# Row maxima from pairs of key columns: half of the pair comes as a difference, added back after a Relu

## The edit

For a pair of query tiles the 512 unmasked keys are no longer scored one by one. The projection also makes differences of keys, key k minus key k+256, and splits them into three bf16 parts like the keys (VectorE, ScalarE and GpSimd, once for each batch); they are stored behind the keys in the scratch and loaded with them, so a row of keys is 1,280 columns instead of 1,024. A "diff" piece holds the scores of two query tiles with the 256 differences, and ScalarE writes its Relu to SBUF (`above`, two buffers). A "left" piece holds the scores of the same two tiles with keys 256 to 511; VectorE adds `above` to it and takes the maximum in one instruction of 256 columns per tile. Since max(a, b) = b + Relu(a - b), the result is the same maximum. In the loop, three of four pairs of tiles go this way (the heads of index 1 keep plain reductions for tiles 4 and 5); before the loop all do. Two matmuls of 256 columns replace one of 512, and the number of ring pieces stays the same. GpSimd's four instructions for the weights of the shared expert, which stood at the end of quad 0, are put into quads 1 to 4, one in each.

```diff
+PAIRED = (((7, 6), (5, 4)), ((7, 6),))
+
+def head_pieces(j, paired):
+    masked = [("masked", 2 * j + g, tuple((q, k0, w) for q, k0, w, _ in bank))
+              for bank in HEAD_BANKS if bank[0][3] for g in range(2)]
+    alone = [q for q in range(CG, TB) if q not in sum(paired, ())]
+    others = masked + [("plain", 2 * j + g, ((q, 0, CH),)) for q in alone for g in range(2)]
+    out = []
+    for t, rows in enumerate(paired):
+        inner = others[len(others) * t // len(paired):len(others) * (t + 1) // len(paired)]
+        out += [("diff", 2 * j + g, rows) for g in range(2)] + inner[:2]
+        out += [("left", 2 * j + g, rows) for g in range(2)] + inner[2:]
+    return out
...
 def piece_cost(kind, what):
-    return sum(w + 70 for _, _, w in what)
+    if kind == "diff":
+        return 0
+    return 2 * (DW + 70) if kind == "left" else sum(w + 70 for _, _, w in what)
...
         def ring_taken(eng, x):
             if x >= 0:
-                eng.wait_ge(s_shift_free if x in SHIFTS else s_ring_free, TAKEN[x] + 1)
+                eng.wait_ge({"shift": s_shift_free, "diff": s_above}.get(RING_PIECES[x][1], s_ring_free), TAKEN[x] + 1)
...
# GpSimd
+                if n % 2 == 0:
+                    pool.wait_ge(s_kd_mid, b + 1)
+                    nc.gpsimd.tensor_tensor(qk_parts[:, b % 2, 1, 2, S:KW], kd[:, b % 2, 1, :], qk_parts[:, b % 2, 1, 1, S:KW],
+                                            ALU.subtract).then_inc(s_kd_low, 1)
...
                 for s, (c, k, q0) in enumerate(STEPS):
+                    if s == CG and 1 <= n <= 1 + len(IC):
+                        shared_weights(n - 1)
...
-                if isinstance(i, int) and n == 0:
-                    shared_weights()
...
# ScalarE
+                if u == 0:
+                    act.wait_ge(s_kd, b + 1)
+                    nc.scalar.activation(qk_parts[:, b % 2, 1, 0, S:KW], kd[:, b % 2, 0, :], ACT.Copy).then_inc(s_kd_hi, 1)
...
+            def keep_above(x):
+                t = TAKEN[x]
+                if t >= 2:
+                    ring_taken(act, left_of(BY_ACT["diff"][t - 2]))
+                ring_written(act, x)
+                nc.scalar.activation(above[:, t % 2, :], ps[:, ring_bank(x), :], ACT.Relu).then_inc(s_above, 1)
...
+                        for x in RING_AT[n]:
+                            if x in BY_ACT["diff"] and (s, h) == (RING_PIECES[x][0] // SLOTS, min(RING_PIECES[x][0] % SLOTS, 1)):
+                                keep_above(x)
...
# VectorE
+                if u == 0:
+                    if b >= 2:
+                        dve.wait_ge(s_kd_low, b - 1)
+                    dve.wait_ge(s_sum, n * 2 + 2)
+                    V.tensor_tensor(kd[:, b % 2, 0, :], ra[1][:, 0:DW], ra[1][:, DW:CH], ALU.subtract).then_inc(s_kd, 1)
...
+                    elif kind == "left":
+                        t = TAKEN[RING_INDEX["diff", n, h, what]]
+                        dve.wait_ge(s_above, t + 1)
+                        for k, q in enumerate(what):
+                            cols = slice(k * DW, (k + 1) * DW)
+                            last = V.tensor_tensor_reduce(out=junk[:, bank - 5, cols], in0=ps[:, bank, cols],
+                                                          in1=above[:, t % 2, cols], scale=1.0, scalar=LOW, op0=ALU.add,
+                                                          op1=ALU.max, accum_out=leftmax[m][:, row, q - CG:q - CG + 1])
                     else:
                         q = what[0][0]
                         last = V.reduce_max(leftmax[m][:, row, q - CG:q - CG + 1], ps[:, bank, :], AX.X)
...
# TensorE
+                    parts = what
+                    if kind in ("diff", "left"):
+                        parts = tuple((q, S if kind == "diff" else DW, DW) for q in what)
+                    last = row_scores(m, bank, h, parts)
```

More of the change, by code:

```diff
@@ L49 @@
 CG = CH // T
+DW = CH // 2
+KW = S + DW
 TOP = 2
@@ L88 @@
 RING = 3
-def head_pieces(j):
-    order = [("masked" if bank[0][3] else "plain", tuple((q, k0, w) for q, k0, w, _ in bank)) for bank in HEAD_BANKS]
-    return [(kind, 2 * j + g, what) for kind, what in order for g in range(2)]
+PAIRED = (((7, 6), (5, 4)), ((7, 6),))
[10 more added lines that the diff above has]
+    return out
 def piece_cost(kind, what):
-    return sum(w + 70 for _, _, w in what)
+    if kind == "diff":
+        return 0
+    return 2 * (DW + 70) if kind == "left" else sum(w + 70 for _, _, w in what)
 def quad_pieces(n):
-    near = [("max", n + 1) + x for x in head_pieces(1)] if n + 1 < NQ else []
-    far = [("max", n + 2) + x for x in head_pieces(0)] if n + 2 < NQ else []
-    whole = sum(piece_cost(k, w) for j in range(HC) for k, _, w in head_pieces(j))
+    near = [("max", n + 1) + x for x in head_pieces(1, PAIRED[1])] if n + 1 < NQ else []
+    far = [("max", n + 2) + x for x in head_pieces(0, PAIRED[0])] if n + 2 < NQ else []
+    whole = sum(piece_cost(k, w) for j in range(HC) for k, _, w in head_pieces(j, PAIRED[j]))
     slots, total = [], 0
@@ L141, in first_pieces @@
 def first_pieces():
-    out = [(None, kind, 0, h, what) for j in range(HC) for kind, h, what in head_pieces(j)]
+    out = [(None, kind, 0, h, what) for j in range(HC) for kind, h, what in head_pieces(j, PAIRED[0])]
     out.append((None, "shift", 0, None, None))
-    return out + [(None, kind, 1, h, what) for kind, h, what in head_pieces(0)]
+    return out + [(None, kind, 1, h, what) for kind, h, what in head_pieces(0, PAIRED[0])]
 RING_PIECES, RING_AT = [], {}
@@ L151 @@
 RING_INDEX = {e[1:]: x for x, e in enumerate(RING_PIECES)}
-SHIFTS = [x for x, e in enumerate(RING_PIECES) if e[1] == "shift"]
-TAKEN = {x: (SHIFTS.index(x) if x in SHIFTS else x - sum(y < x for y in SHIFTS)) for x in range(len(RING_PIECES))}
-SHIFT_STEP = {RING_PIECES[x][2]: RING_PIECES[x][0] // SLOTS for x in SHIFTS if RING_PIECES[x][0] is not None}
+BY_ACT = {kind: [x for x, e in enumerate(RING_PIECES) if e[1] == kind] for kind in ("shift", "diff")}
+BY_DVE = [x for x, e in enumerate(RING_PIECES) if e[1] not in BY_ACT]
+TAKEN = {x: t for which in (BY_DVE, *BY_ACT.values()) for t, x in enumerate(which)}
+SHIFT_STEP = {RING_PIECES[x][2]: RING_PIECES[x][0] // SLOTS for x in BY_ACT["shift"] if RING_PIECES[x][0] is not None}
 LAST_MAX = {n: max(x for x, e in enumerate(RING_PIECES) if e[2] == n and e[3] is not None) for n in range(NQ)}
@@ L162, in adaln_block @@
     qs_d = nc.dram_tensor("q_parts_scratch", [NQ, NP, DK * HQ, S], BF16, kind="Internal").ap()
-    ks_d = nc.dram_tensor("k_parts_scratch", [NQ, NP, DK * HQ, S], BF16, kind="Internal").ap()
+    ks_d = nc.dram_tensor("k_parts_scratch", [NQ, NP, DK * HQ, KW], BF16, kind="Internal").ap()
     slot_d = nc.dram_tensor("slot_rows_scratch", [ST * T, RW], F32, kind="Internal").ap()
@@ L213, in adaln_block @@
             qa[m] = sb(f"qa{m}", [128, HC * S], BF16, at=att)
-            ka[m] = sb(f"ka{m}", [128, HC * S], BF16, at=att)
-        sb("spare", [T, 12 * CH - T], at=att)
+            ka[m] = sb(f"ka{m}", [128, HC * KW], BF16, at=att)
+        above = sb("above", [T, 2, CH], at=att)
+        kd = sb("kd", [128, 2, 2, DW], at=att)
+        sb("spare", [T, 12 * CH - T - 2 * CH - 4 * DW - 3 * HC * DW // 2], at=att)
         v4 = [sb(f"v4_{m}", [T, TB, HQ, VW], at=att) for m in range(3)]
@@ L237, in adaln_block @@
         rot = sb("rot", [128, 2, 2, 2, CH], at=pre)
-        qk_parts = sb("qk_parts", [128, 2, 2, NP, S], BF16, at=pre)
+        qk_parts = sb("qk_parts", [128, 2, 2, NP, KW], BF16, at=pre)
         pre.close()
@@ L343, in adaln_block @@
         s_shift_free = sem("s_shift_free")
+        s_above = sem("s_above")
+        s_kd = sem("s_kd")
+        s_kd_hi = sem("s_kd_hi")
+        s_kd_rest = sem("s_kd_rest")
+        s_kd_mid = sem("s_kd_mid")
+        s_kd_low = sem("s_kd_low")
         s_mrest = sem("s_mrest")
@@ L486, in _ @@
                     sp.dma_start(ka[m][g * HG + KR:(g + 1) * HG, :], ones_d.bitcast(BF16)).then_inc(s_ones, 16)
-                    sp.dma_start(qa[m][g * HG + KR:g * HG + KS, :], ones_d[0:KS - KR, :].bitcast(BF16)).then_inc(s_ones, 16)
+                    sp.dma_start(qa[m][g * HG + KR:g * HG + KS, :], ones_d[0:KS - KR, 0:HC * S // 2].bitcast(BF16)).then_inc(s_ones, 16)
             def spill(b):
@@ L493, in spill @@
                         sp.wait_ge(cut, (b * 2 + 1) * 2 + w + 1)
+                        if w:
+                            sp.wait_ge((s_kd_hi, s_kd_mid, s_kd_low)[p], b + 1)
                         at = NP - 1 - p if w else p
                         dst = scr[b * NG:(b + 1) * NG, at, :, :].rearrange("g r s -> r g s")
-                        sp.dma_start(dst, qk_parts[:, b % 2, w, p, :]).then_inc(s_spill[b % 2], 16)
+                        sp.dma_start(dst, qk_parts[:, b % 2, w, p, 0:KW if w else S]).then_inc(s_spill[b % 2], 16)
             def load_quad(i, r):
@@ L507, in load_quad @@
                         dst_q = qa[m][at:at + rows_in, :].rearrange("r (j s) -> r j s", j=HC)
```

(52 more changed lines are left out.)

## What the kernel has to compute

```python
Q = _rope(split_heads(x @ W_q.T), pos)
K = _rope(split_heads(x @ W_k.T), pos)
score = jnp.einsum('bnqd,bnkd->bnqk', Q, K) / jnp.sqrt(jnp.float32(D_K))
score = jnp.where(causal[None, None], -jnp.inf, score)
attn = jax.nn.softmax(score, axis=-1)      # needs the maximum of every row of scores
out = jnp.einsum('bnqk,bnkd->bnqd', attn, V)
```

## Where the time went without the edit

| what | value |
|---|---|
| time, median of 3 runs | 833.82 us (833.5 to 835.5) |
| the profiled execution | 839.68 us, span 838.0 us |
| mean granted TensorE clock | 0.939 |
| busy, share of the span | PE 87%, DVE 72%, ACT 62%, POOL 40% |
| loop over the quads | from about 106 us to about 510 us |

### Its profile

The page is one execution under the profiler, slowest core; times in us unless marked ns, Lnnn a source line. Parts: engine busy times, 40 slices in busy tenths (PEclk is TensorE's granted clock), DMA queues, the critical chain, the costliest instruction groups (busy, mean ns, idle before and its releaser), DMA issues.

```text
span 838.0 us, 17735 instructions
## 1 busy us (share of the span) xinstructions
PE 731.7 (87%) x5168; PEld 389.9 (47%) x5168; DVE 606.7 (72%) x1906; ACT 517.6 (62%) x1001; POOL 331.1 (40%) x539
## 2 busy tenths in 40 slices
PE   2998898999999999999999998767878989999870
PEld 1552122222222222222222343646767979999870
DVE  5899987999999999999999962385593323333443
ACT  2772275777777877778777778734424646666550
POOL 1348214222223222232222212407718888666552
PEclk9996588999999999999999999778999999999995
DMA  9244101101111001110011019802313322223425
GB/s 251 87 139 153 48 20 39 38 18 27 40 40 37 23 23 40 39 40 20 23 41 39 3 38 179 146 1 73 91 40 93 79 77 84 67 66 101 119 90 150
DMA packets 64759, 56.99 MB, mean 68 GB/s; under 512 B 10798, under 2 KB 52398, under 8 KB 64668
## 3 DMA queue, kind: packets, MB, share of 16 engines
q1 hardware_dynamic: 58924, 44.40, 21.5%
q0 software_dynamic: 4480, 9.64, 3.2%
q10 hardware_dynamic: 1264, 1.84, 0.7%
HBM read 31.90 MB, written 23.55 MB: 66 GB/s over the span
## 4 chain that ended last, share of the span: by engine, by line
PE 50%; DVE 28%; issue 9%; ACT 6%; DMA 3%; POOL 1%; SPq 1%; ACTq 0%; POOLq 0%; DVEq 0%
DVE junk L1106 13%; PE ps L1544 10%; PE ps L1721 8%; PE ps L1492 8%; PE ps L1732 5%; DVE leftmax L1132 5%; PE ps L1566 4%; PE ps L1742 2%; DVE rowmax L1106 2%; PE ps L1628 2%; PE ps L1523 2%; PE ps L1636 2%; ACT probs L873 2%; DMA routed_results_scratch<-y_s,s_dest 1%; PE ps L1709 1%
## 5 line engine op out<-in xcount | busy, mean ns | idle before, releaser
L873 ACT ACTIVATE probs<-ps 128x1024 f32<-128x1024 f32 (+3 forms) x384 | 294.4, 812 | 109.1 <-PE ps L1566 108.1
L1106 DVE CUSTOM_DVE_ANT_0 junk<-ps,tri 128x512 f32<-128x512 f32 (+3 forms) x512 | 217.8, 487 | 11.8 <-PE ps L1492 10.8
L1492 PE MATMUL ps<-ka,qa 61*128 61x512 bf16 (+3 forms) x768 | 204.7, 347 | 20.5 <-DVE leftmax L1132 6.3
L1566 PE MATMUL ps<-qa,ka 64*128 64x512 bf16 (+3 forms) x768 | 169.1, 333 | 2.8 <-ACT probs L873 2.3
L1544 PE MATMUL ps<-probs,v 128*32 128x512 f32 (+3 forms) x1536 | 166.5, 506 | 3.0 <-issue 2.3
L1132 DVE TENSOR_REDUCE leftmax<-ps 128x1 f32<-128x512 f32 x256 | 158.7, 682 | 14.1 <-PE ps L1492 12.4
L701 POOL TENSOR_SCALAR_AFFINE_SELECT probs<-probs 128x512 f32<-128x512 f32 x128 | 81.1, 634 | 202.8 <-ACT probs L873 202.5
L1492 PEld LDWEIGHTS ps<-ka,qa 61*128 61x128 bf16 x768 | 52.3, 95 | 210.2 <-DVE rowmax L1106 99.5
L769 POOL DMA_INDIRECT routed_results_scratch<-y_s,s_dest x76 | 76.3, 1004 | 43.1 <-issue 37.6
L710 POOL DMA_INDIRECT slot_rows_scratch<-rows,slot x64 | 64.0, 1000 | 60.0 <-DVE slot L1282 41.8
L1421 DVE TENSOR_TENSOR hid_s<-sg,ps 128x352 f32<-128x352 f32 x76 | 39.6, 521 | 44.7 <-ACT sg L983 44.3
(11 more groups left out here) (184 smaller groups left out, 1042.7 us busy)
## 6 DMA issues: line engine op xcount, KB each, us to landing
slot_rows_scratch<-cst SPq DMA_DIRECT2D x1, 5396.0 KB, 36.0
srow<-slot_rows_scratch SPq DMA_DIRECT2D x76, 71.0 KB, 1.9
q_parts_scratch<-qk_parts SPq DMA_DIRECT2D x12, 256.0 KB, 2.4
k_parts_scratch<-qk_parts SPq DMA_DIRECT2D x12, 256.0 KB, 2.4
qa<-q_parts_scratch SPq DMA_DIRECT2D x32, 96.0 KB
ka<-k_parts_scratch SPq DMA_DIRECT2D x32, 96.0 KB
xs<-in_x SPq DMA_DIRECT2D x4, 512.0 KB, 9.9
qa<-q_parts_scratch SPq DMA_DIRECT2D x32, 64.0 KB
```

What stands on the lines that cost most here:

```text
L873: nc.scalar.activation(probs[s % 4][:, 2 * h:2 * h + 2, 0:CH - q0], ps[:, 2 * h:2 * h + 2, q0:CH], ACT.Exp, scale=SCALE).then_inc(s_exp, 1)
L1106: last = V.tensor_tensor_reduce(out=junk[:, bank - 5, at:at + w], in0=ps[:, bank, at:at + w], in1=tri[:, CH - w:CH], scale=1.0, scalar=LOW ...
L1492: last = MM(ps[:, bank, at:at + w], qa[m][g0:g0 + KS, c0 + q * T:c0 + (q + 1) * T], ka[m][g0:g0 + KS, c0 + k0:c0 + k0 + w], start=True, st ...
L1566: last = MM(ps[:, 2 * pair + g, q0:CH], ka[m][g * HG:(g + 1) * HG, at + kb * T:at + (kb + 1) * T], qa[m][g * HG:(g + 1) * HG, at + c * CH ...
```

## Measured

Change in run time: +5.4%.

The changed kernel takes 878.85 us (875.39 to 890.14) against 834.6 us for the kernel before: a ratio of 1.0537, with a 95% interval of 1.0501 to 1.0573. It is 5.4% slower. The longest of its ten runs, 890.14 us, was a slow execution, and the ratio leaves it out.

The account below looks back on a forecast made before the run. The prediction took VectorE to bound the loop over quads, and ScalarE after the change. Its terms, 35 + 4 + 2 - 4 = 37 us saved, with a little kept back, gave 800 us, range 782 to 824 us.

Parts of the forecast that it names:

- VectorE bounds the loop, since it is busy for 142.97 of 150 us: Loop over quads, middle stretch: VectorE the bound, PE partly waiting; 43 us off VectorE's 360 us, 35 us of time saved.
- Two plain reductions cost 1.24 us, two fused maxima 0.74 us; a Relu costs 0.56 us: Loop, about 86 pairs: each saves VectorE 0.50 us, 43 us in all; their Relus put 48 us on ScalarE.
- ScalarE has room and fills up to 95%: Loop: ScalarE rises from 290 to 338 us, then bounds the stretch; 95% filled, it needs about 355 us instead of 390.
- Three engines share one ring in a fixed order, for which a little was kept back: Ring: each of three engines can stall the others; a little of the 37 us sum held back, no size stated.
- The setup costs 4 us, the spread of GpSimd's weight steps gives 2 us back: Projection: eight more VectorE instructions and hand-offs lose 4 us; GpSimd's 3.71 us of weight steps, delaying three masks, return perhaps 2.
- The pairs ahead of the loop save 4 us: Before the loop: 12 pairs save up to 6 us of VectorE, of which 4 were counted.
- The strongest rival: Every quad: Exps, masks and values come late, 1.2 us lost per quad over 14 quads, 850 us; slower had chance 0.08.

## Review

### Why the prediction was wrong

Forecast were 800 us and a gain; measured were 878.85 us, 44 us more than the kernel before. **The main cause is the places of the ring pieces: a diff piece (the scores with the key differences) counted as cost 0 in the plan, so three or four pieces fell into one place of a step, and TensorE waited for a bank with the next scores still unwritten.** With the same pairs and a cost for the diff pieces, which spreads the pieces, the kernel took 854.7 us, so the places cost 24 us. About 9 of them are TensorE's clock, which fell to half seven times in the crowded loop and once in the spread one, at about 1.5 us each. With plain reductions in these crowded places, without a single Relu, the kernel took 865.2 us (one run), 35 us more than in the spread places in the same order (830.1 us). **The second cause is ScalarE's Relus, about 20 us.** In the spread places, cutting them from 512 to 64 columns took the time from 854.7 to 834.6 us. The last 4.6 us, down to the 830.1 us of plain reductions, are left for the short Relus, the added matmuls and the hand-off between the engines. Places and Relus do not simply add: in the crowded places the pairs cost 14 us (865.2 to 878.9), in the spread ones 25 us (830.1 to 854.7).

Step by step:

- *VectorE bounds the loop, since it is busy for 142.97 of 150 us.* This step failed, and with it the 35 us of gain. Where the pairs' Relus are nearly free (834.6 us) VectorE is busy for 307 us of a 370 us stretch, and where the same places hold plain reductions (830.1 us) for 353 us; the steps take the same time in both to within 0.1 us. So the pairs as a whole gained nothing even with their Relus cut short. The chain of waits of the kernel before, followed over 60 us of the loop, ran 44% through TensorE and 48% through VectorE: it passed through the two by turns, and the forecast took the waits of the ring matmuls on VectorE for slack of TensorE. With VectorE's work cut the chain ran 70% through TensorE, in a quad as long as before.
- *Two plain reductions cost 1.24 us, two fused maxima 0.74 us; a Relu costs 0.56 us.* These sizes were right: 0.37 us for one fused maximum and 0.55 us for one Relu were measured.
- *ScalarE has room and fills up to 95%.* This failed too. ScalarE was 75% busy before (113.20 of 150 us) and is 77% busy after (114.90), in a longer loop. Its idle time lies in waits for scores, and only about half of the Relus' time went into it: the six Relus of a quad are 3.3 us of ScalarE's time, and in the spread places a quad takes 25.7 us with plain reductions, 26.0 us with short Relus and 27.3 us with full ones. Where two Relus stand between the two Exps of a step they delay the second Exp (it starts 1.87 us after the first, and 1.13 us with short Relus), and a bank for TensorE with it.
- *Three engines share one ring in a fixed order, for which a little was kept back.* This term was far too small: about 3 us (797 rounded up to 800) stood where the runs show 24. The forecast counted pieces and their prices but not where the plan puts them. A cost is what keeps pieces apart, and the diff pieces had none, since VectorE does no work on them. The three steps of a quad with crowded places grew by 1.9, 1.6 and 1.4 us.
- *The setup costs 4 us, the spread of GpSimd's weight steps gives 2 us back.* Right in kind: 4.6 us more ahead of the loop and 5.4 us less in it, so that the two alone made the kernel 832.4 us. The gain was larger than forecast because TensorE had stood idle for 2.3 us until the first of the masks behind GpSimd's steps was done, and its granted clock was then 0.53 and 0.50 from 135 to 142 us; with the steps spread it was 1.00 there.
- *The pairs ahead of the loop save 4 us.* Nothing came of this: the first shift, which closes the first maxima, came at 94.8 us with pairs and at 94.6 us with the setup and no pairs.
- *The strongest rival was that ScalarE waits for diff pieces which TensorE has not yet written, at 850 us.* The side was right, and so was the trouble with a fixed order, but its direction was reversed: the Relus have no idle time ahead of them in the loop, and it is TensorE that waits for the Relu (up to 1.23 us in front of the fourth piece). The size, 1.2 us a quad, was half of the 2.4 us at full clock.

A load of function tables with every Relu would have made things worse still, and there was none: the line of the Exps has one table load before the change and one after it, and the Relus, 86 of which stand among the Exps, have none of their own. The Trainium skill says in "ScalarE: Activation LUTs", under "Table sets: the hidden batching unit", that cheap functions such as Relu are in every set of tables. The trace agrees.

What bounds a quad of 25.9 us, now that VectorE's amount of work alone doesn't, was not isolated. TensorE's matmuls cover 350 to 360 of 370 us in the spread places (short Relus and plain reductions), but no run took matmuls away. Nor was a plan tried in which the Relus never stand two in one place.

### What to carry to other kernels

An engine that is 95% busy bounds a loop only if the loop shortens when its work is cut; look at how the chain of waits is shared before counting its saving, and price the engine that the work moves to by where the new instruction stands in its order. When several engines share a ring of buffers in a fixed order, a plan must space the pieces by the time for which a buffer is held, whoever reads it: a piece that costs the one reader nothing still takes a bank until the other one has come to it. And a helping instruction put between two links of a chain is not free, however idle that engine looks on average: here the Relus cost about half of their time on an engine that was idle for a quarter of its own.

### What the runs showed of the hardware

A short stall of TensorE in a dense loop can cost twice. In the changed kernel TensorE was busy for 0.94 of the 1.5 us from 380.5 us on; in the next three stretches of 1.5 us the granted clock was 0.72, 0.50 and 0.65, and that quad took 29.8 instead of 28.3 us. This came in seven of fifteen quads. The quad before it had the same stall (0.95 of 1.5 us) and kept a clock of 1.00; what decides between the two is not shown. With plain reductions in the spread places the mean clock from 110 to 480 us was 1.00.

ScalarE's Relu takes 0.60 us for 512 columns and 0.22 us for 64 (medians). The Trainium skill gives 186 ns plus 0.833 ns per column for an instruction with immediate operands ("ScalarE: Activation LUTs", "What ACT_TABLE_LOAD costs"), which is an estimate of 0.61 and 0.24 us; the trace agrees to within 0.02 us.
